# Adding the attention mask with TensorE instead of VectorE ahead of the row maxima, in one stage of a four-layer decoder

## The chip, the cores and the metric

The kernel runs on one core of one Trainium2 chip. The metric is the device time of one execution in microseconds, as a median of several runs. A decoder of four layers is one program of 74,841 instructions; the change touches one of its stages, the second (L0x).

## The reference

The input x has 16 batches of 128 rows and 256 channels. Each layer adds an attention, a cross attention and a feed-forward part to x. The stage in question is the cross attention of layer 0, with 32 heads of 8 channels:

```python
q = hidden @ Wq; k = hidden @ Wk; v = hidden @ Wv      # 32 heads of 8
q = q * cos + rotate_half(q) * sin                     # the same for k
scores = einsum('bhqd,bhkd->bhqk', q, k) / sqrt(8) + attention_mask
w = softmax(scores)
attn = einsum('bhqk,bhkd->bhqd', w, v)
a_scores = einsum('bhqd,bhkd->bhqk', q, adapter @ Wk) / sqrt(8)
attn += tanh(gate) * softmax(a_scores) @ (adapter @ Wv)
x = x + attn @ Wo
```

The mask is -1e9 or 0 and is the same for all heads of a batch. Only the first softmax has it; the second, over the adapter, has none.

## The kernel before

The stage `L0_xattn` handles one batch per turn, in a pipeline over turns (`ring_of_three`: three turns ahead of a loop, four times three turns in the loop, four behind it). In turn b, TensorE computes scores for batch b + 1 ("ahead"), the softmax and the mixing with the values for batch b ("here"), the projections for batch b + 2 ("entering") and the output of batch b - 1 ("behind"). The order of work of each engine is written out by hand in its function `turn`, and semaphores join the engines.

The 32 heads of the two softmaxes make four blocks i = 0 to 3. Blocks 0 and 1 are set s = 0 (keys from x, with the mask), blocks 2 and 3 are set s = 1 (keys from the adapter). Each block has 16 heads: four row groups r of 32 partitions, with four heads each, side by side in the 512 columns of a PSUM bank. `work_bank[r]` is that bank of row group r; its four banks serve both kinds of scores in turn.

For each block the scores are made twice:
- `scores_tensor` (L970) makes them with queries on partitions, four matmuls of 32x128x512. VectorE finds each row's maximum per head from them (`maxima_vector`, L1056). In set 0 it first adds the mask (L1048) into an SBUF tile `masked`, all four banks, and then reduces that tile.
- `shifts_tensor` makes them one turn later with keys on partitions (L985), preceded in set 0 by the transposed mask (`mask_tensor`, L960: 16 matmuls of 32x32x512 against the identity, one group of four for each bank, with a semaphore increment at L957 ahead of each group), and subtracts the maxima with L990. ScalarE then takes the exponential of each bank (L1029).

`wait_free` is the wait ahead of a bank's next use. For `scores_tensor` in a steady turn it waits for ScalarE's exponential of that bank. For `shifts_tensor` it waits by `rows_read`: for set 0 until the addition has read the bank (`masked_ready`), for set 1 until the maximum has (`top_found`).

After block 0's maxima VectorE normalises an old block; after block 1's it splits the maxima (`split_vector`) and rotates the keys (L1359 to L1361), then block 2, later the rotation of the queries and block 3. The sync engine loads each batch's mask twice, plain (64 KB) and transposed in rows (256 KB), three batches ahead.

An fp32 matmul shows as two weight loads and two passes in the trace, so that a mask block of 16 matmuls has 32 of each.

Of the kernel before, what the change touches and what calls it, by code (L numbers as in the profile page):

```python
# [15 lines left out]
C = D // 128  # L16
# [885 lines left out]
class QuadRows:  # L902
# [6 lines left out]
    def __init__(self, ph, weights):  # L909
        kit = ph.kit  # L910
        self.ph, self.kit = ph, kit
        self.headmask, self.rowselect = weights.headmask, weights.rowselect
        self.select = ph.sb("select", [128, self.SLOTS], BF16)
        self.qT = [ph.sb(f"qT{i}", [128, C, 128]) for i in range(self.SETS)]
        self.kT = ph.sb("kT", [128, C, 128])
        self.kM = [[ph.sb(f"kM{i}{s}", [128, C, self.SLOTS, 128]) for s in range(2)] for i in range(self.SETS)]
        self.v = [[ph.sb(f"v{i}{s}", [128, self.H, self.WIDE]) for s in range(2)] for i in range(self.SETS)]
        self.top, self.rest = ph.sb("top", [128, 2, self.H]), ph.sb("rest", [128, 2, self.H])
        self.parts, self.topT = ph.sb("parts", [128, self.ROUNDS, 128], BF16), ph.sb("topT", [128, self.ROUNDS, 128], BF16)
        self.P = ph.sb("P", [128, 2, self.ROWS, 512])  # L920
        self.raw = ph.sb("raw", [128, 2, 512])
        self.masked, self.masked_ready = ph.sb("masked", [128, self.ROWS, 512]), ph.batch_sem("masked_ready", 8)
        self.level = ph.sb("level", [128, 1])
        self.inv = ph.sb("inv", [128, 16])
        self.part = ph.sb("part2", [128, 128])
        self.o, self.oT = ph.sb("o", [128, D]), ph.sb("oT", [128, C, 128])
        self.work_bank, self.raw_bank, self.out_bank = kit.bank[2:6], kit.bank[6], kit.bank[7]
        self.top_out = [kit.bank[s][:, 0:128].bitcast(BF16) for s in range(2)]
        self.y_out = self.out_bank[:, 0:D]
        self.scored, self.top_found, self.shifted, self.p_ready = (ph.batch_sem(n, 16) for n in ("scored", "top_found", "shifted", "p_ready"))  # L930
        self.top_split, self.top_turned, self.topT_ready = (ph.batch_sem(n, 2) for n in ("top_split", "top_turned", "topT_ready"))
        self.mixed, self.raw_ready, self.raw_turned, self.o_part = (
            ph.batch_sem(n, self.ROUNDS) for n in ("mixed", "raw_ready", "raw_turned", "o_part"))
        self.o_turned, self.oT_ready = ph.batch_sem("o_turned"), ph.batch_sem("oT_ready")
        self.made_once, self.masking, self.cleared = ph.sem("heads_made_once"), ph.sem("masking"), ph.sem("heads_cleared")
# [25 lines left out]
                      mask[rows, c, :].unsqueeze(1).to_broadcast([32, 4, 128]), start=True, stop=False,  # L961
                      tile_position=(32 * r, 32 * c))

    def scores_tensor(self, pe, n, i, wait_free):

        s, c = divmod(i, C)
        for r in range(self.ROWS):
            rows = self.rows_of(r)
            wait_free(i, r)
            pe.matmul(self.work_bank[r][:, :], self.qT[n][rows, c, :], self.kM[n][s][rows, c, :, :],  # L970
                      start=True, stop=True).then_inc(self.scored.sem, 1)

    def shifts_tensor(self, pe, n, i, mask_T, wait_free):

# [61 lines left out]
        act.wait_ge(self.top_turned.sem, self.top_turned.after(b, s + 1))  # L1036
        act.copy(self.topT[:, 2 * s:2 * s + 2, :], self.top_out[s]).then_inc(self.topT_ready.sem, 1)

    def maxima_vector(self, dve, b, i, mask):

        s, c = divmod(i, C)
        heads = lambda t: t.rearrange("p (h k) -> p h k", h=4)
        if s == 0:
            if c == 1:
                dve.wait_ge(self.top_found.sem, self.top_found.after(b, 4))
            for r in range(self.ROWS):
                dve.wait_ge(self.scored.sem, self.scored.after(b, 4 * i + r + 1))
                dve.tensor_tensor(heads(self.masked[:, r, :]), heads(self.work_bank[r][:, :]),  # L1048
                                  mask.unsqueeze(1).to_broadcast([128, 4, 128]), ALU.add).then_inc(self.masked_ready.sem, 1)
        for r in range(self.ROWS):  # L1050
            if s == 0:
                dve.wait_ge(self.masked_ready.sem, self.masked_ready.after(b, 4 * i + r + 1))
            else:
                dve.wait_ge(self.scored.sem, self.scored.after(b, 4 * i + r + 1))
            scores = self.masked[:, r, :] if s == 0 else self.work_bank[r][:, :]
            dve.tensor_reduce(self.top[:, s, 16 * c + 4 * r:16 * c + 4 * r + 4], heads(scores), X, ALU.max,  # L1056
                              negate=True).then_inc(self.top_found.sem, 1)

    def rows_read(self, b, i, r):

        done = self.masked_ready if i < C else self.top_found
        return done.sem, done.after(b, 4 * i + r + 1)

    def split_vector(self, dve, b, s, step):

# [42 lines left out]
def L0_xattn(kit):  # L1108
# [5 lines left out]
    with ExitStack() as ctx:  # L1114
# [5 lines left out]
        rope, gate = weights.rope, weights.gate  # L1120
        turned_part = ph.sb("part", [128, C, 128])
        ctxT = ph.sb("ctxT", [128, SETS, C, 128])
        mask_T, mask = ph.sb("mask_T", [128, SETS, 4, 128]), ph.sb("mask", [128, SETS, 128])
        ctx_loaded, mask_loaded = ph.batch_sem("ctx_loaded", 16), ph.batch_sem("mask_loaded", 32)
        dve_own, gated = ph.sem("dve_own"), ph.sem("gated")
        turns = ph.sem("turns")
        (normed, turned, xT_ready, q_made, k_made, y_made, q_ready, kT_ready, k_ready, ck_ready, y_read) = (
# [6 lines left out]
        def _(sp):  # L1134
# [3 lines left out]
                sp.dma_start(ctxT[:, n:n + 1, :, :], dram["ctxT"][bass.ds(b, 1)].rearrange("a (k p) n -> p a k n", p=128)).then_inc(ctx_loaded.sem, 16)  # L1138

            def load_mask(b, n):  # L1140
                sp.dma_start(mask[:, n:n + 1, :], dram["mask"][bass.ds(b, 1)].rearrange("a p n -> p a n")).then_inc(mask_loaded.sem, 16)
                sp.dma_start(mask_T[:, n:n + 1, :, :], dram["maskrows"][bass.ds(b, 1)].rearrange("a p c n -> p a c n")).then_inc(mask_loaded.sem, 16)

            def replace(b, n):
                sp.wait_ge(ctx_loaded.sem, ctx_loaded.after(b + SETS - 1))
# [23 lines left out]
        def _(pe):  # L1169
            weights.wait(pe)  # L1170

            def turn(b, n, at_b):
# [4 lines left out]
                def score_free(i, r):  # L1177
                    if here and i >= 1:
                        pe.wait_ge(at.p_ready.sem, at.p_ready.after(b, 4 * (i - 1) + r + 1))
                    elif behind:  # L1180
                        pe.wait_ge(at.p_ready.sem, at.p_ready.after(b - 1, 12 + r + 1))
                    elif here:
                        pe.wait_ge(at.top_found.sem, at.top_found.after(b, 12 + r + 1))
                    elif i >= 1:
                        pe.wait_ge(*at.rows_read(b + 1, i - 1, r))

                def shift_free(i, r):
                    if ahead:
                        pe.wait_ge(*at.rows_read(b + 1, i, r))
                    elif i >= 1:  # L1190
                        pe.wait_ge(at.p_ready.sem, at.p_ready.after(b, 4 * (i - 1) + r + 1))
                    else:
                        pe.wait_ge(at.p_ready.sem, at.p_ready.after(b - 1, 12 + r + 1))

                def scores(i):
                    if i == 0:
                        pe.wait_ge(q_ready.sem, q_ready.after(b + 1))
                        pe.wait_ge(k_ready.sem, k_ready.after(b + 1))
                        pe.wait_ge(ck_ready.sem, ck_ready.after(b + 1))
                    at.scores_tensor(pe, ahead_n, i, score_free)  # L1200

                def shifts(i):
                    if i % C == 0:
                        pe.wait_ge(at.topT_ready.sem, at.topT_ready.after(b, i // C + 1))
                    if i == 0:
                        pe.wait_ge(mask_loaded.sem, mask_loaded.after(b))
                    at.shifts_tensor(pe, here_n, i, mask_T[:, here_n, :, :], shift_free)

                if at_b == -1:
                    pe.wait_ge(at.made_once, at.MADE + 1)  # L1210
# [136 lines left out]
        def _(dve):  # L1347
# [21 lines left out]

            def turn(b, n, at_b):  # L1370
                here, behind, ahead, entering = 0 <= at_b < B, 1 <= at_b <= B, 0 <= at_b + 1 < B, at_b + 2 < B
                ahead_n, enter_n = (n + 1) % SETS, (n + 2) % SETS

                def maxima(i):
                    if i == 0:
                        dve.wait_ge(mask_loaded.sem, mask_loaded.after(b + 1))
                    at.maxima_vector(dve, b + 1, i, mask[:, ahead_n, :])

                if ahead:
                    maxima(0)  # L1380
                step.restart()
                if at_b + 3 < B:
                    dve.wait_ge(turned.sem, turned.after(b + 2))
# [8 lines left out]
                    leaving.finish(dve, step)  # L1392
                    leaving.first(dve)
                if ahead:
                    maxima(1)
                    at.split_vector(dve, b + 1, 0, step)
                if entering:
                    rotate(b + 2, bank[0], k_made, 2, at.kT, kT_ready)
                if ahead:
                    maxima(2)  # L1400
                if entering:
                    spread_keys(b + 2, enter_n)
                if behind:
# [7 lines left out]
                if entering:  # L1411
                    rotate(b + 2, bank[1], q_made, 0, at.qT[enter_n], q_ready)
                if ahead:
                    maxima(3)
                if here:
                    at.normalize_vector(dve, b, 1, gate, step)
                if ahead:
# [2759 lines left out]
def layout(inputs):  # L4177
# [22 lines left out]
    arrays["L1_xattn_wkx"], arrays["L1_xattn_wvx"] = np.ascontiguousarray(wx[:, :1024]), np.ascontiguousarray(wx[:, 1024:])  # L4200
    ctx, mask = arrays.pop("ctx_2048"), arrays.pop("mask_Bx1xSxS_fk0")[:, 0]
    arrays["ctx"], arrays["ctxT"] = ctx, np.ascontiguousarray(ctx.transpose(0, 2, 1))
    mask_T = np.tile(mask.transpose(0, 2, 1).reshape(B, 4, 32, S).transpose(0, 2, 1, 3), (1, 4, 1, 1))
    arrays["mask"], arrays["maskrows"] = np.ascontiguousarray(mask), np.ascontiguousarray(mask_T)
    arrays.update(constants())
    return arrays

# [13 lines left out]
```

## Time and profile before

| | |
|---|---|
| Median of 3 runs | 3611.16 us (3610.52 to 3613.82) |
| The profiled execution's own time | 3611.16 us |
| Its span | 3609.4 us |
| TensorE, VectorE, ScalarE busy | 2951.6, 2413.3, 1623.4 us |
| Mean granted clock of TensorE | 0.92 of full speed |
| Stage L0x, 124 to 672 us | 548 us, TensorE busy 518.6, VectorE 395.8 |

PE is TensorE's matmuls and PEld its weight loads, DVE is VectorE, ACT is ScalarE, SP the sync engine. Matmul ends are modelled, so that start times are what can be compared. A number in brackets at the end of a row is idle time of that engine just before, with the instruction that ended it.

### The profile page before, as it was taken

The page shows a single profiled execution, that of the slowest core. Times are in us where ns is not written, and L with a number is a line of the kernel's source. Part 1 is how long each engine was busy: PE and PEld are TensorE (multiplying, and loading weights), DVE is VectorE, ACT ScalarE, POOL GpSimd, SP SyncE. Part 2 cuts the span into 40 slices and gives each one's busy share as a digit, 9 for nine tenths or more (in the row PEclk, how much of TensorE's full clock was granted, in tenths as well). Part 3 has the DMA queues.
Part 4 walks back from the last instruction along what each step waited for, and adds up shares of the span by engine and source line. Part 5 has one row for each costly group of instructions (what it writes and reads, how often), then busy time and mean ns, then how long its engine had stood idle before and what let it go on. Part 6 is the DMA issues. An engine that isn't in the chain of part 4 may idle for free. (4 is left out here: it accounts for less than half of the span.)

```text
span 3609.4 us, 74841 instructions
## 1 busy us (share of the span) xinstructions
PE 2951.6 (82%) x27311; PEld 2117.5 (59%) x27312; DVE 2413.3 (67%) x6299; ACT 1623.4 (45%) x4064; POOL 372.1 (10%) x461
## 2 busy tenths in 40 slices
PE   7799999544587898999999999468676789976998
PEld 6566666311365556666666666346455767754886
DVE  6777777688677666666766666777686138846663
ACT  2244444477343555555555555222464234422441
POOL 2100000000052111111111111000011000000110
PEclk9899999755698999999999999789998999988999
DMA  3000000000310000000000000300000000011703
GB/s 103 18 18 18 17 13 10 1 0 0 123 47 2 2 1 3 1 1 3 1 1 3 1 1 2 101 1 0 10 10 5 0 0 1 0 31 35 216 33 109
DMA packets 97160, 85.45 MB, mean 24 GB/s; under 512 B 17696, under 2 KB 85984, under 8 KB 96480
## 3 DMA queue, kind: packets, MB, share of 16 engines
q1 hardware_dynamic: 90800, 74.60, 7.1%
q10 hardware_dynamic: 5808, 7.41, 0.6%
q8 instruction: 125, 2.05, 0.2%
q0 software_dynamic: 384, 1.05, 0.1%
q14 instruction: 43, 0.35, 0.0%
HBM read 74.64 MB, written 8.39 MB: 23 GB/s over the span
## 5 line engine op out<-in xcount | busy, mean ns | idle before, releaser
L3190 PE MATMUL bank<-L1w_w,L1x_xqT 128*128 128x512 f32 x640 | 304.5, 599 | 2.1 <-DVE L1x_xqT L3458 2.1
L3464 DVE TENSOR_REDUCE L1x_ssq<-L1x_square 128x4 f32<-128x512 f32 x192 | 131.6, 685 | 185.6 <-ACT L1x_square L3317 179.7
L1029 ACT ACTIVATE L0x_P<-bank,L0x_level 128x512 f32<-128x512 f32 x256 | 154.9, 687 | 140.7 <-PE bank L990 140.7
L890 DVE TENSOR_TENSOR x_sb<-x_sb,bank 128x256 f32 (+1 forms) x112 | 47.0, 419 | 229.9 <-PE bank L208 187.1
L3416 POOL TENSOR_TENSOR L1x_square<-L1x_square,L1x_total 128x512 f32<-128x512 f32 x128 | 133.0, 1039 | 603.8 <-DVE L1x_total L3492 603.8
L3341 ACT ACTIVATE L1x_square<-bank,L1x_top 128x128 f32<-128x128 f32 x512 | 181.6, 374 | 20.3 <-DVE L1x_top L3486 20.3
L3251 PE MATMUL bank<-L1w_wp,L1x_catb 128*128 128x256 bf16 x1536 | 188.4, 273 | 0.1
L3317 ACT ACTIVATE L1x_square<-bank 128x512 f32<-128x512 f32 x192 | 114.8, 598 | 147.0 <-PE bank L3190 147.0
L3190 PEld LDWEIGHTS bank<-L1w_w,L1x_xqT 128*128 128x128 f32 x640 | 115.4, 192 | 99.5 <-issue 95.2
L3347 ACT COPY L1x_PT<-bank 128x512 f32<-128x512 f32 x128 | 75.9, 593 | 215.5 <-PE bank L3234 215.5
L3251 PEld LDWEIGHTS bank<-L1w_wp,L1x_catb 128*128 128x128 bf16 x1536 | 150.2, 98 | 35.3 <-issue 17.1
L3329 ACT ACTIVATE L1x_hatT<-bank,L1w_affine 128x512 f32<-128x512 f32 x192 | 148.0, 771 | 33.0 <-PE bank L3212 33.0
L3243 PE MATMUL bank<-L1x_PT,L1x_v 128*128 128x256 f32 x512 | 140.3, 398 | 26.9 <-ACT L1x_PT L3347 26.8
L3224 PEld LDWEIGHTS bank<-L1x_hatT 128*128 128x128 f32 x1024 | 136.4, 197 | 12.4 <-ACT L1x_hatT L3329 7.2
L3496 DVE TENSOR_TENSOR L1x_yc<-bank,L1w_smooth 128x512 bf16<-128x512 f32 x128 | 88.0, 688 | 79.6 <-PE bank L3243 79.5
L3472 DVE TENSOR_TENSOR L1x_hat<-bank,L1x_inv 128x512 f32<-128x512 f32 x192 | 129.5, 682 | 16.7 <-PE bank L3212 16.7
L3224 PE MATMUL bank<-L1x_hatT 128*128 128x128 f32 x1024 | 139.4, 280 | 0.0
L3212 PEld LDWEIGHTS bank<-ident,L1x_hat 128*128 128x128 f32 x768 | 88.9, 142 | 85.1 <-DVE L1x_hat L3472 50.1
L191 PE MATMUL bank<-ident,xn 128*128 128x128 f32 x288 | 64.7, 309 | 90.1 <-DVE xn L183 32.7
L3486 DVE TENSOR_REDUCE L1x_top<-bank 128x4 f32<-128x512 f32 x128 | 86.9, 689 | 64.1 <-PE bank L3224 62.2
L3234 PE MATMUL bank<-ident,L1x_square 128*128 128x128 f32 x512 | 82.4, 284 | 56.8 <-POOL L1x_square L3416 53.8
L970 PE MATMUL bank<-L0x_kM,L0x_qT 32*128 32x512 f32 x512 | 117.3, 648 | 8.7 <-issue 6.6
(658 smaller groups left out, 7384.8 us busy)
## 6 DMA issues: line engine op xcount, KB each, us to landing
L3f_wgu<-in_L_ffn_Wg SPq DMA_DIRECT2D x8, 704.0 KB, 9.6
L3f_wgu<-in_L_ffn_Wu SPq DMA_DIRECT2D x8, 704.0 KB, 10.7
L0x_mask_T<-in_maskrows SPq DMA_DIRECT2D x16, 256.0 KB, 3.0
L1a_wp_quarter<-in_L_xattn_wproj SPq DMA_DIRECT2D x4, 1024.0 KB, 5.7
L3x_ctxT<-in_ctxT SPq DMA_DIRECT2D x32, 128.0 KB, 2.1
L3f_wd<-in_L_ffn_Wd SPq DMA_DIRECT2D x8, 512.0 KB, 9.7
turned_sends<-L3r_sendT ACTq DMA_DIRECT2D x16, 256.0 KB, 2.1
L3e_sends<-turned_sends SPq DMA_DIRECT2D x16, 256.0 KB, 3.1
```

What stands on the lines that cost most here:

```text
L970: pe.matmul(self.work_bank[r][:, :], self.qT[n][rows, c, :], self.kM[n][s][rows, c, :, :], start=True, stop=True).then_inc(self.scored.sem, 1)
L1029: act.activation(self.P[:, i % 2, r, :], self.work_bank[r][:, :], ACT.Exp, bias=self.level[:, :]).then_inc(self.p_ready.sem, 1)
L3190: last = pe.matmul(made_bank[n % 4][:, :], inputs(SOURCE[n], k), w[:, k, 4 * n:4 * n + 4, :], start=(k == 0), stop=(k == C - 1))
L3224: last = pe.matmul(score_bank[m % 3][:, j * 128:(j + 1) * 128], hatT[:, q, :], hatT[:, k, :], start=True, stop=True)
L3243: last = pe.matmul(mix_bank[m % 2][:, j * 128:(j + 2) * 128], v[:, g, :], PT[:, m % 2, j * 128:(j + 2) * 128], start=True, stop=True)
L3251: last = pe.matmul(y_bank[:, 0:D], catb[:, m % 3, j * 128:(j + 1) * 128], wp[:, 4 * m + j, i, :], start=(m == 0 and j == 0 and i == 0), st ...
L3317: act.activation(square[:, (n + 2) % 3, :], made_bank[n % 4][:, :], ACT.Square).then_inc(squared.sem, 1)
L3329: act.activation(hatT[:, 4 * n:4 * n + 4, :], flip_bank[n % 2][:, :], ACT.Identity, scale=affine[:, 0, KIND[n]:KIND[n] + 1], bias=affine[: ...
L3341: last = act.activation(P[:, m % 3, j * 128:(j + 1) * 128], score_bank[m % 3][:, j * 128:(j + 1) * 128], ACT.Exp, bias=top[:, h:h + 1], ac ...
L3416: pool.tensor_tensor(rows, rows, total[:, 4 * m:4 * m + 4].unsqueeze(2).to_broadcast([128, 4, 128]), ALU.mult).then_inc(shared.sem, 1)
L3464: dve.tensor_reduce(ssq[:, 4 * n:4 * n + 4], square[:, (n + 2) % 3, :].rearrange("p (h e) -> p h e", h=4), X, ALU.add).then_inc(sum_ready. ...
L3472: dve.tensor_tensor(hat[:, n % 2, :].rearrange("p (h e) -> p h e", h=4), made_bank[n % 4][:, :].rearrange("p (h e) -> p h e", h=4), part.u ...
```

## The change

The mask of set 0 is added in PSUM by TensorE, in both kinds of scores. `scores_tensor` issues the 16 mask matmuls first, for all four banks, and the score matmuls then accumulate onto them. VectorE's additions and the tile `masked` go, and all maxima are read from PSUM. A bank is free for the next user when its maximum has been found, in all blocks. Mask and transposed mask arrive in one load of 512 KB, both in the layout of row groups, and TensorE waits for it ahead of block 0's scores.

```diff
-    def scores_tensor(self, pe, n, i, wait_free):
+    def scores_tensor(self, pe, n, i, mask, wait_free):
         s, c = divmod(i, C)
+        if s == 0:
+            for r in range(self.ROWS):
+                wait_free(i, r)
+                self.mask_tensor(pe, mask, r)
         for r in range(self.ROWS):
             rows = self.rows_of(r)
-            wait_free(i, r)
+            if s == 1:
+                wait_free(i, r)
             pe.matmul(self.work_bank[r][:, :], self.qT[n][rows, c, :], self.kM[n][s][rows, c, :, :],
-                      start=True, stop=True).then_inc(self.scored.sem, 1)
+                      start=(s == 1), stop=True).then_inc(self.scored.sem, 1)
...
-    def maxima_vector(self, dve, b, i, mask):
+    def maxima_vector(self, dve, b, i):
         s, c = divmod(i, C)
-        heads = lambda t: t.rearrange("p (h k) -> p h k", h=4)
-        if s == 0:
-            if c == 1:
-                dve.wait_ge(self.top_found.sem, self.top_found.after(b, 4))
-            for r in range(self.ROWS):
-                dve.wait_ge(self.scored.sem, self.scored.after(b, 4 * i + r + 1))
-                dve.tensor_tensor(heads(self.masked[:, r, :]), heads(self.work_bank[r][:, :]),
-                                  mask.unsqueeze(1).to_broadcast([128, 4, 128]), ALU.add).then_inc(self.masked_ready.sem, 1)
         for r in range(self.ROWS):
-            if s == 0:
-                dve.wait_ge(self.masked_ready.sem, self.masked_ready.after(b, 4 * i + r + 1))
-            else:
-                dve.wait_ge(self.scored.sem, self.scored.after(b, 4 * i + r + 1))
-            scores = self.masked[:, r, :] if s == 0 else self.work_bank[r][:, :]
-            dve.tensor_reduce(self.top[:, s, 16 * c + 4 * r:16 * c + 4 * r + 4], heads(scores), X, ALU.max,
+            dve.wait_ge(self.scored.sem, self.scored.after(b, 4 * i + r + 1))
+            dve.tensor_reduce(self.top[:, s, 16 * c + 4 * r:16 * c + 4 * r + 4],
+                              self.work_bank[r][:, :].rearrange("p (h k) -> p h k", h=4), X, ALU.max,
                               negate=True).then_inc(self.top_found.sem, 1)
-
-    def rows_read(self, b, i, r):
-        done = self.masked_ready if i < C else self.top_found
-        return done.sem, done.after(b, 4 * i + r + 1)
...
-                sp.dma_start(mask[:, n:n + 1, :], dram["mask"][bass.ds(b, 1)].rearrange("a p n -> p a n")).then_inc(mask_loaded.sem, 16)
-                sp.dma_start(mask_T[:, n:n + 1, :, :], dram["maskrows"][bass.ds(b, 1)].rearrange("a p c n -> p a c n")).then_inc(mask_loaded.sem, 16)
+                sp.dma_start(mask[:, n:n + 1, :, :, :], dram["maskrows"][bass.ds(b, 1)].rearrange("a p i c n -> p a i c n")).then_inc(mask_loaded.sem, 16)
...
                 def shift_free(i, r):
                     if ahead:
-                        pe.wait_ge(*at.rows_read(b + 1, i, r))
+                        pe.wait_ge(at.top_found.sem, at.top_found.after(b + 1, 4 * i + r + 1))
...
+                        pe.wait_ge(mask_loaded.sem, mask_loaded.after(b + 1))
-                    at.scores_tensor(pe, ahead_n, i, score_free)
+                    at.scores_tensor(pe, ahead_n, i, mask[:, ahead_n, 0, :, :], score_free)
```

`shifts_tensor` takes its mask from the same tile; VectorE no longer waits for the mask's load.

## Rows read from the trace of the kernel before

**Rows 1.** The page: span, then busy time and instructions per engine.
```profile
span 3609.4 us, 74841 instructions
PE 2951.6 (82%) x27311; PEld 2117.5 (59%) x27312; DVE 2413.3 (67%) x6299; ACT 1623.4 (45%) x4064; POOL 372.1 (10%) x461
```
**Rows 2.** Busy by stretch: length, PE, PEld, DVE, ACT, POOL; clock, DMA share, GB/s.
```profile
124.00:672.00 548.00, 518.64 (x7862) 358.94 (x7862) 395.82 (x929) 244.55 (x482) 6.33 (x14) 0.97 0.06 16
...
326.18:358.12 31.94, 31.56 (x493) 22.07 (x492) 24.40 (x57) 15.19 (x31) 0.00 (x0) 1.00 0.06 16
```
**Rows 3.** Waits, 210 to 600 us: total, times, longest.
```profile
DVE L0x_part L1359 <- PE bank L199: 29.5, 24, 1.3
...
PEld bank L970 <- ACT L0x_P L1029: 11.4, 46, 0.3
PEld bank L985 <- DVE L0x_top L1056: 11.3, 36, 0.3
```
**Rows 4.** Tile L0x_masked, whole run: ns min/median/max, first and last start.
```profile
L1048 DVE TENSOR_TENSOR L0x_masked<-bank,L0x_mask x128: 679/681/694, 145.5 to 630.4; 128x512 f32<-128x512 f32 x128
L1056 DVE TENSOR_REDUCE L0x_top<-L0x_masked x128: 673/676/680, 147.9 to 632.7; 128x4 f32<-128x512 f32 x128
```
**Rows 5.** Timeline of TensorE, first part of one turn: start, us, engine, line.
```profile
326.18 2.15 PE L970 MATMUL bank<-L0x_kM,L0x_qT 32*128 32x512 f32 x8
...
327.21 0.29 PEld L970 LDWEIGHTS bank<-L0x_kM,L0x_qT 32*128 32x128 f32 x2 [0.28 <-ACT L0x_P L1029]
...
328.26 0.20 PEld L191 LDWEIGHTS bank<-ident,xn 128*128 128x128 f32 x2 [0.76 <-issue]
...
330.54 1.57 PE L960 MATMUL bank<-L0x_mask_T,ident 32*32 32x512 f32 x32
...
331.02 0.18 PEld L960 LDWEIGHTS bank<-L0x_mask_T,ident 32*32 32x32 f32 x8
...
332.04 1.17 PE L985 MATMUL bank<-L0x_qT,L0x_kM 32*128 32x128 f32 x32
```
**Rows 6.** Lines L957 and L960 in that mask block.
```profile
L957 PEldq EVENT_SEMAPHORE  x4: 51/51/51, 330.0 to 330.9; - x4
...
L960 PE MATMUL bank<-L0x_mask_T,ident x32: 584/588/612, 330.5 to 331.5; 32*32 32x512 f32 x32
```
**Rows 7.** Timeline, block 1 of the same turn.
```profile
334.94 2.11 PE L970 MATMUL bank<-L0x_kM,L0x_qT 32*128 32x512 f32 x8
...
335.93 0.29 PEld L970 LDWEIGHTS bank<-L0x_kM,L0x_qT 32*128 32x128 f32 x2 [0.28 <-ACT L0x_P L1029]
336.09 2.48 DVE L1048 TENSOR_TENSOR L0x_masked<-bank,L0x_mask 128x512 f32<-128x512 f32 x4 [0.91 <-PE bank L970]
...
338.36 1.52 PE L960 MATMUL bank<-L0x_mask_T,ident 32*32 32x512 f32 x32
```
**Rows 8.** Timeline, blocks 2 and 3 of the same turn.
```profile
344.69 2.48 DVE L1056 TENSOR_REDUCE L0x_top<-bank 128x4 f32<-128x512 f32 x4
...
351.14 1.14 PE L970 MATMUL bank<-L0x_kM,L0x_qT 32*128 32x512 f32 x8
...
352.21 0.81 PEld L1010 LDWEIGHTS bank<-L0x_P,L0x_v 128*32 128x32 f32 x32 [0.76 <-issue]
```
**Rows 9.** Timeline of the first batches.
```profile
147.93 2.46 DVE L1056 TENSOR_REDUCE L0x_top<-L0x_masked 128x4 f32<-128x512 f32 x4
...
153.01 2.46 DVE L1056 TENSOR_REDUCE L0x_top<-L0x_masked 128x4 f32<-128x512 f32 x4
...
169.69 2.21 PE L960 MATMUL bank<-L0x_mask_T,ident 32*32 32x512 f32 x32
```
**Rows 10.** Timeline where the loop begins again.
```profile
294.97 1.46 PE L970 MATMUL bank<-L0x_kM,L0x_qT 32*128 32x512 f32 x8 [2.04 <-issue]
296.37 0.44 PE L191 MATMUL bank<-ident,xn 128*128 128x128 f32 x2
```
**Rows 11.** DMA issues, 124 to 672 us: times, KB each, us to landing.
```profile
L0x_mask_T<-in_maskrows SPq DMA_DIRECT2D x16, 256.0 KB, 3.0
```

More of the change, by code:

```diff
@@ L921, in __init__ @@
         self.raw = ph.sb("raw", [128, 2, 512])
-        self.masked, self.masked_ready = ph.sb("masked", [128, self.ROWS, 512]), ph.batch_sem("masked_ready", 8)
         self.level = ph.sb("level", [128, 1])
@@ L1122, in L0_xattn @@
         ctxT = ph.sb("ctxT", [128, SETS, C, 128])
-        mask_T, mask = ph.sb("mask_T", [128, SETS, 4, 128]), ph.sb("mask", [128, SETS, 128])
-        ctx_loaded, mask_loaded = ph.batch_sem("ctx_loaded", 16), ph.batch_sem("mask_loaded", 32)
+        mask = ph.sb("mask", [128, SETS, 2, 4, 128])
+        ctx_loaded, mask_loaded = ph.batch_sem("ctx_loaded", 16), ph.batch_sem("mask_loaded", 16)
         dve_own, gated = ph.sem("dve_own"), ph.sem("gated")
@@ L1184, in score_free @@
                     elif i >= 1:
-                        pe.wait_ge(*at.rows_read(b + 1, i - 1, r))
+                        pe.wait_ge(at.top_found.sem, at.top_found.after(b + 1, 4 * (i - 1) + r + 1))
                 def shift_free(i, r):
                     if ahead:
-                        pe.wait_ge(*at.rows_read(b + 1, i, r))
+                        pe.wait_ge(at.top_found.sem, at.top_found.after(b + 1, 4 * i + r + 1))
                     elif i >= 1:
@@ L1204, in shifts @@
                         pe.wait_ge(at.topT_ready.sem, at.topT_ready.after(b, i // C + 1))
-                    if i == 0:
-                        pe.wait_ge(mask_loaded.sem, mask_loaded.after(b))
-                    at.shifts_tensor(pe, here_n, i, mask_T[:, here_n, :, :], shift_free)
+                    at.shifts_tensor(pe, here_n, i, mask[:, here_n, 1, :, :], shift_free)
                 if at_b == -1:
@@ L1371, in turn @@
                 here, behind, ahead, entering = 0 <= at_b < B, 1 <= at_b <= B, 0 <= at_b + 1 < B, at_b + 2 < B
[L1372 to L1377, printed above, removed]
+                enter_n = (n + 2) % SETS
                 if ahead:
-                    maxima(0)
+                    at.maxima_vector(dve, b + 1, 0)
                 step.restart()
@@ L1394, in turn @@
                 if ahead:
-                    maxima(1)
+                    at.maxima_vector(dve, b + 1, 1)
                     at.split_vector(dve, b + 1, 0, step)
@@ L1399, in turn @@
                 if ahead:
-                    maxima(2)
+                    at.maxima_vector(dve, b + 1, 2)
                 if entering:
@@ L1413, in turn @@
                 if ahead:
-                    maxima(3)
+                    at.maxima_vector(dve, b + 1, 3)
                 if here:
@@ L4202, in layout @@
     arrays["ctx"], arrays["ctxT"] = ctx, np.ascontiguousarray(ctx.transpose(0, 2, 1))
-    mask_T = np.tile(mask.transpose(0, 2, 1).reshape(B, 4, 32, S).transpose(0, 2, 1, 3), (1, 4, 1, 1))
-    arrays["mask"], arrays["maskrows"] = np.ascontiguousarray(mask), np.ascontiguousarray(mask_T)
+    arrays["maskrows"] = in_rows(np.stack([mask, mask.transpose(0, 2, 1)], axis=1))
     arrays.update(constants())
```

## The prediction

> **What bounds the kernel now.** I began with the page: 3609.4 us of span, TensorE busy 82% of it [rows 1]. The profiled execution took 3611.16 us, which is also the median of the three runs, so 1.8 us lie outside the span and the sum below starts from 3611.16. The edit touches one stage, so next I read the busy times by stretch [rows 2]: the stage takes 548 us with TensorE busy 518.6 of them and VectorE 395.8. One turn of its steady loop (batch to batch, 326.18 to 358.12) takes 31.94 us at the full granted clock (1.00, that is 2.4 GHz), with TensorE busy 31.56 and VectorE only 24.40. VectorE therefore has 7.5 us to spare in each turn, and TensorE has next to nothing. A "busy" TensorE also hides its small waits, so I looked at who waits for whom [rows 3]. VectorE waits for TensorE ahead of each rotation of keys and of queries (29.5 us in 24 times, 1.2 us each). TensorE waits for ScalarE's exponentials (11.4 us in 46 times) and for VectorE's maxima (11.3 us in 36 times). The last wait looks like a late VectorE but isn't one: those maxima follow a rotation for which VectorE had itself been waiting on TensorE, so the chain starts at TensorE and an idle VectorE doesn't shorten it.
>
> **What leaves VectorE.** 128 additions of 128x512 at a median of 681 ns [rows 4], 87 us in all, eight a turn, 2.48 us for a group of four. Their maxima were read from SBUF (median 676 ns) and now come from PSUM. The group of four maxima that does so already takes 2.48 us [rows 8] against 2.46 from SBUF [rows 9]: no change. In the steady turn the 4.96 us of relief is slack, because VectorE already waits for TensorE before each rotation; I count it as nothing. Cover there is 1.2 us before each rotation, and this change only widens it.
>
> **What TensorE gains.** Two mask blocks more in each turn, of 16 matmuls 32x32x512 (32 weight loads and 32 passes in the profile). The same block exists twice a turn for the transposed scores. From its start to the next stage of work is 1.50 us (330.54 to 332.04) [rows 5]. Most of this is not issue time: the fourth bank's weight loads begin at 331.02 [rows 5], 0.48 after the first bank's, and the next matmuls follow 1.02 later. The semaphore step ahead of that bank starts about 0.1 earlier, at 330.9 [rows 6]; a held bank is held at this step, so up to 0.1 comes on top.
>
> The score blocks that receive the masks don't run freely. In block 0 of a turn (326.18) the fourth bank is released by ScalarE's exponential and starts at 327.21, and the next work starts at 328.26, 1.05 later [rows 5]. In block 1 it is 335.93 [rows 7], again with about 1.05 behind it. The first three banks' masks need 0.48 in all and fit inside the 1.03 from 326.18 to 327.21 (block 1: 0.99), so they cost nothing there. If the releases all came at once, they would cost their 0.48 too. Behind the last release now stand 0.1 + 1.02 of masks and then all four scores, unheld, which take 1.07 (351.14 to 352.21) [rows 8], where before stood 1.05. Each block costs 1.02 + 1.07 - 1.05 = 1.04, with the semaphore step 1.1. Two blocks: 2.2 us a turn. Bounds: 0 if all hides in the waits for banks, 1.50 + 0.1 each if the issue of the block doesn't overlap the releases.
>
> **The rule of the Trainium skill on packing.** The rows show 1.50 us for 16 tiles whose matmuls are noted at a median of 588 ns, and 1.02 of it lie behind the last bank's first load [rows 5, 6]. The Trainium skill (TensorE: Matmul & The Clock Gate, Measured speedup vs the span model) says that packed tiles together take one matmul's duration and about 4 ns for each further tile. By it, as an estimate, only some 0.6 us would stand behind the last release and the two blocks would cost 1.2 us a turn, where the rows give 2.2. The sum goes by the rows.
>
> **The waits that move.** A bank of scores used to be free for the next user after its addition; now it is free after its maximum, and the maxima start later, since no score is complete before all masks are in. Followed through one turn:
> - Transposed masks of block 0. Scores start at 327.21 + 1.1 = 328.3. The first is readable 1.15 later (334.94 to 336.09) [rows 7], and four maxima take 2.48: 331.95, with 0.05 to 0.1 for the signal 332.0. TensorE needs the fourth bank at 331.02 + 1.1 = 332.1. It just fits: 0.
> - Transposed masks of block 1. Scores start at 335.93 + 1.1 + 1.1 = 338.15, readable at 339.3, the last maximum done at 341.8, signalled at 341.9. TensorE wants the fourth bank at 338.36 + 0.48 + 2.2 = 341.05 [rows 7]. It waits 0.85 more, 0.9 rounded. Before, the fourth addition ended at 336.09 + 2.48 = 338.57, in time for 338.84.
> Behind this wait in TensorE's queue stand the transposed scores of block 1, the key projections and score blocks 2 and 3, and ScalarE's second group of exponentials waits for them; nothing later makes up for it. VectorE, later by the same amount, still reaches each rotation before TensorE does.
> Sum: 2.2 + 0.9 = 3.1 us for a steady turn.
>
> **The other turns.** Sixteen batches are scored. In the first one VectorE is the slower side: its additions and maxima follow each other without a gap, and the maxima of block 1 end at 153.01 + 2.46 = 155.47 [rows 9]. There the change gains. Block 0's maxima end at 150.39 now, and about 2.45 - 1.50 = 0.95 earlier after, at 149.45; block 1's then at 149.45 + 1.1 + 1.15 + 2.48 = 154.2, a gain of 1.2 us. The second batch pays 3.1 and some 0.4 more, because TensorE is slower there (the mask block at 169.69 takes 2.21 us [rows 9], that at 330.54 takes 1.57 [rows 5]). Together +2.3. The 14 others give 14 x 3.1 = 43.4. Three times, where the loop begins again, TensorE has stood still for 2 us without a releaser in the profile; its banks are long free by then and block 0 takes only 1.40 (294.97 to 296.37) [rows 10]; there masks and scores take 3 x 0.24 + 1.02 + 1.07 = 2.8, 1.4 instead of 1.1: +0.9 in all. The total is 2.3 + 43.4 + 0.9 = 46.6, say 47 us.
>
> **Loads.** One load of 512 KB replaces one of 64 KB and one of 256 KB. That of 256 KB landed 3.0 us after issue [rows 11]. TensorE now needs it at the scores, one turn sooner than before, still more than a turn (31.94 us) behind its issue. Even at twice the time it costs nothing; the sync queue has one issue less to make. The bound if cover failed is 3 us, once per batch.
>
> **Rivals.**
> - Cheaper masks: where the banks come one by one, only the last bank's own matmul (0.59) [rows 6] stands behind its release and the scores follow at once. A block then costs 0.59 + 1.07 - 1.05 = 0.6, and with the wait of 0.9 a turn costs 2.1: 14 x 2.1 + 1.3 + 0.9 = 31.6, 3643 us. Against it speaks the 1.02 behind the last bank. This is the packing rule of the Trainium skill (TensorE: Matmul & The Clock Gate) at work in this kernel.
> - Dearer: releases of banks slip too, so that each block costs its whole 1.5 and the first transposed masks, which had only 0.1 us of margin, wait as well: 1.5 + 1.5 + 0.9 + 0.4 = 4.3 a turn, 62 in all, 3673 us. The margin of 0.1 speaks for it, the calm repetition of the turns against it.
> - Hidden: TensorE's waits for banks (about 1 us in each of the two blocks) swallow the masks, and the new order of waits costs nothing. Then only the 1.2 us at the start are left: 3610 us. It needs the scores of the first banks to run between the masks, but all masks are issued first.
> - Faster: VectorE sets the turn after all, through its maxima. Then, with these waits as bound, TensorE's 11.3 us of waits for maxima (36 in the 12 turns of that view, 14 us over the stage) leave along with the 1.2 at the start while the masks hide: 3596 us. It decides where VectorE stops waiting for the rotation's projections; now it waits 1.2 us there each time, so the case would need that row to be wrong.
> - The edit does what it says in every case: the additions are gone from the code.
>
> **How the numbers follow.** Forecast 0.68, 3650 to 3667 us (per turn 2.6 to 3.6); cheaper masks 0.09; dearer 0.12; hidden 0.06, faster 0.03; 0.02 for something else. The time is 3611.16 + 47 = 3658 us, +1.3%. Leaving out hidden, faster and most of dearer gives a range of 3638 to 3670. A measurement of this kernel tells 0.2%, 7 us, from no change: faster 0.03, within 0.06, slower 0.91.
>
> **What would show it.** A steady turn of about 35 us instead of 31.94. Four mask blocks in it; about 1.0 us between the last bank's mask loads and the scores; scores at 1.07 from start to next. VectorE about 4.9 us less busy per turn. A wait of TensorE for the maxima ahead of the second transposed mask block, near 0.9, and none to speak of ahead of the first. VectorE waiting longer, not shorter, for projections. The prediction is wrong if the two new blocks take clearly less than 1 us each over before, if the turn keeps 32 us, or if the other stages move by more than 2 us.

## The result, and the profile after

The changed kernel takes 3670.28 us as a median of four runs (3666.87 to 3672.94), against 3611.79 for the kernel before (four runs, 3610.52 to 3613.82). The ratio is 1.0162, with a 95% interval of 1.0146 to 1.0178: 58.5 us slower. The forecast was 3658 with a range up to 3670. The direction was right, and so were the steps of a steady turn; the prices of the three turns at the loop's start and of the last scored batch were too low.

Two lines of the page answer to [rows 1]:

```profile
span 3667.4 us, 76638 instructions
PE 3012.6 (82%) x28335; PEld 2124.4 (58%) x28336; DVE 2337.3 (64%) x6171; ACT 1624.9 (44%) x4064; POOL 372.6 (10%) x461
```

VectorE's busy time fell by 76 us and TensorE's rose by 61. TensorE has 1024 matmuls more, 2 x 32 for each of 16 batches. The stage and one steady turn, by stretch, answer to [rows 2]:

```profile
124.00:727.00 603.00, 574.08 (x8886) 361.78 (x8886) 320.04 (x800) 244.79 (x482) 6.33 (x14) 0.97 0.06 20
...
347.09:382.31 35.22, 34.84 (x560) 22.24 (x556) 19.66 (x49) 15.21 (x30) 0.00 (x0) 1.00 0.06 20
```

A steady turn has grown from 31.94 to 35.22 us at the full granted clock, and VectorE is busy for 19.66 of it instead of 24.40. The stage has grown from 548 to 603 us, so nearly all of the loss is in it. The timeline of the first part of that turn answers to [rows 5 and 7] (start, length, engine, line; L959 are masks of either kind, L974 the scores, L989 the transposed scores, L1048 VectorE's maxima):

```profile
346.07 0.18 PEld L959 LDWEIGHTS bank<-L0x_mask,ident 32*32 32x32 f32 x8 [0.40 <-issue]
347.09 0.31 PEld L974 LDWEIGHTS bank<-L0x_kM,L0x_qT 32*128 32x128 f32 x8 [0.84 <-issue]
...
348.16 0.20 PEld L191 LDWEIGHTS bank<-ident,xn 128*128 128x128 f32 x2 [0.76 <-issue]
...
350.43 0.61 PEld L959 LDWEIGHTS bank<-L0x_mask,ident 32*32 32x32 f32 x32 [0.20 <-issue]
351.88 0.98 PEld L989 LDWEIGHTS bank<-L0x_qT,L0x_kM 32*128 32x128 f32 x32 [0.84 <-issue]
...
357.10 0.31 PEld L974 LDWEIGHTS bank<-L0x_kM,L0x_qT 32*128 32x128 f32 x8 [0.84 <-issue]
...
358.26 2.49 DVE L1048 TENSOR_REDUCE L0x_top<-bank 128x4 f32<-128x512 f32 x4 [3.23 <-PE bank L974]
...
359.55 0.30 PEld L959 LDWEIGHTS bank<-L0x_mask,ident 32*32 32x32 f32 x16 [0.17 <-issue]
360.26 0.18 PEld L959 LDWEIGHTS bank<-L0x_mask,ident 32*32 32x32 f32 x8 [0.42 <-issue]
360.86 0.18 PEld L959 LDWEIGHTS bank<-L0x_mask,ident 32*32 32x32 f32 x8 [0.42 <-issue]
361.88 0.98 PEld L989 LDWEIGHTS bank<-L0x_qT,L0x_kM 32*128 32x128 f32 x32 [0.84 <-issue]
```

Each step can be read here. From the last bank's mask loads to the scores there are 347.09 - 346.07 = 1.02 us, and the scores take 348.16 - 347.09 = 1.07. The transposed masks of block 0 run without a wait (one group of 32 at 350.43). Those of block 1 come bank by bank, 0.60 apart at the end (360.26, 360.86), which is the pace of VectorE's maxima, and the fourth bank is 1.31 behind the first instead of 0.48.

What the prediction didn't see lies where turns are not steady. The first is the loop's start. The timeline of the first of the three answers to [rows 10]:

```profile
306.52 1.84 PE L959 MATMUL bank<-L0x_mask,ident 32*32 32x512 f32 x32 [2.31 <-issue]
308.29 0.77 PE L974 MATMUL bank<-L0x_kM,L0x_qT 32*128 32x512 f32 x1
309.24 2.08 PE L974 MATMUL bank<-L0x_kM,L0x_qT 32*128 32x512 f32 x7 [0.18 <-issue]
311.26 0.69 PE L191 MATMUL bank<-ident,xn 128*128 128x128 f32 x2
```

The masks take 1.77 us (306.52 to 308.29), close to the 1.74 forecast for a start, but the scores take 2.97 (308.29 to 311.26) instead of 1.07. The rows by stretch, with the granted clock as the third number from the end, tell most of the reason:

```profile
306.50:308.30 1.80, 1.78 (x33) 0.73 (x33) 0.00 (x0) 0.00 (x0) 0.00 (x0) 1.00 0.05 9
308.30:311.30 3.00, 2.82 (x13) 0.72 (x9) 0.69 (x1) 0.00 (x0) 0.00 (x0) 0.58 0.02 5
311.30:315.40 4.10, 4.10 (x45) 3.45 (x42) 2.30 (x4) 0.37 (x1) 0.00 (x0) 0.50 0.00 0
```

TensorE stands still for 2.3 us at the branch, and soon after it has the lower level of its clock (0.50 is 1.2 GHz). The kernel before also stands still at each start. Behind the first it kept the full clock, behind the second (and the third) it didn't:

```profile
295.00:299.00 4.00, 4.00 (x62) 2.91 (x74) 2.87 (x5) 0.59 (x2) 0.00 (x0) 1.00 0.02 4
...
394.00:397.50 3.50, 3.50 (x42) 3.03 (x41) 3.50 (x7) 0.37 (x1) 0.00 (x0) 0.56 0.00 0
```

The changed kernel has the lower clock behind its first and second start, and the full clock behind its third. Even there the block is slower than forecast: masks 1.77 us (527.56 to 529.33) and scores 1.74 (529.33 to 531.07), 3.5 together instead of 2.8. So the clock is not all of it; what else slows the scores right behind a branch no run here shows.

The second is the last scored batch. It has no projections for a coming batch, so less work lies between the scores and the transposed masks:

```profile
671.08 1.14 PE L974 MATMUL bank<-L0x_kM,L0x_qT 32*128 32x512 f32 x8
672.15 1.08 PE L1014 MATMUL bank<-L0x_P,L0x_v 128*32 128x128 f32 x32
672.31 2.48 DVE L1048 TENSOR_REDUCE L0x_top<-bank 128x4 f32<-128x512 f32 x4 [1.71 <-PE bank L974]
673.16 2.84 PE L959 MATMUL bank<-L0x_mask,ident 32*32 32x512 f32 x32
...
675.93 1.17 PE L989 MATMUL bank<-L0x_qT,L0x_kM 32*128 32x128 f32 x32
```

The masks start 2.08 us after the scores (in a steady turn 350.43 - 347.09 = 3.34), run into the maxima and take 2.77 us (673.16 to 675.93) instead of 1.45.

To sum up the stage I took one mark in every transposed block, four for each batch, the start of its subtractions (L990 before, L994 after). The last marks of the two kernels are

```profile
668.38 0.40 PE L990 MATMUL bank<-L0x_topT,L0x_select 32*128 32x128 bf16 x16
```

```profile
723.50 0.40 PE L994 MATMUL bank<-L0x_topT,L0x_select 32*128 32x128 bf16 x16
```

which are 55.1 us apart. The scores of a batch are made one turn ahead of its marks. By these 64 marks the 55.1 are made of:

| | forecast | measured |
|---|---|---|
| first two batches | +2.3 | +1.5 |
| ten steady turns | 31 (3.1 each) | 32.4 (3.24 each) |
| three turns at the loop's start | 10.2 (3.4 each) | 14.5 (7.5, 4.7 and 2.3) |
| last scored batch | 3.1 | 6.4 |
| block 3 of the turn before it | 0 | 0.4 |
| the stage | 46.6 | 55.1 |

The rest, from the last mark to the end of the span, took 2941.0 us before and 2943.9 after. Over the profiles of before, after, e1 to e7 and e9 it lay between 2941.0 and 2951.0 with no order in it, so I don't count those 2.9 us as the change's. The prediction had named a move of more than 2 us there as a sign that it is wrong; with this variation the sign was too fine to tell anything.

### The profile page after: what moved, and what is told of

Same layout as the page of the kernel before. It is cut to its first block and busy times, and to the rows that moved or that the text cites. A ratio compares the mean times of both kernels' runs of the same rounds, so it can differ in the third digit from the quotient of the medians.

```text
span 3667.4 us, 76638 instructions
## 1 busy us (share of the span) xinstructions
PE 3012.6 (82%) x28335; PEld 2124.4 (58%) x28336; DVE 2337.3 (64%) x6171; ACT 1624.9 (44%) x4064; POOL 372.6 (10%) x461
## 3 DMA queue, kind: packets, MB, share of 16 engines
q0 software_dynamic: 384, 1.05, 0.1%
## 5 line engine op out<-in xcount | busy, mean ns | idle before, releaser
L1048 DVE TENSOR_REDUCE L0x_top<-bank 128x4 f32<-128x512 f32 x256 | 159.1, 684 | 103.2 <-PE bank L974 100.1
L959 PE MATMUL bank<-L0x_mask,ident 32*32 32x512 f32 x2048 | 134.3, 614 | 6.5 <-issue 6.5
```

The source lines that it names most:

```text
L959: pe.matmul(self.work_bank[r][32 * c:32 * c + 32, :], self.kit.ident[rows, rows], mask[rows, c, :].unsqueeze(1).to_broadcast([32, 4, 128]) ...
```

## The experiments

The ratios below are to the kernel before on the same chip and in the same session, where its median was 3614.3 (e1 to e4), 3614.5 (e5 to e8) and 3610.6 us (e9). The changed kernel was timed only for the result, so a difference in microseconds against it is good to a few of them; the marks compare one profile of each kernel.

**e1: VectorE's relief and the new release of banks, without the new masks.** The kernel adds no mask to the scores at all: the new mask matmuls are left out, and the transposed ones read zeros.

```diff
-        if s == 0:
-            for r in range(self.ROWS):
-                wait_free(i, r)
-                self.mask_tensor(pe, mask, r)
         for r in range(self.ROWS):
-            if s == 1:
-                wait_free(i, r)
+            wait_free(i, r)
...
-                      start=(s == 1), stop=True).then_inc(self.scored.sem, 1)
+                      start=True, stop=True).then_inc(self.scored.sem, 1)
...
-    arrays["maskrows"] = in_rows(np.stack([mask, mask.transpose(0, 2, 1)], axis=1))
+    arrays["maskrows"] = in_rows(np.zeros((B, 2, S, S), np.float32))
```

> The changed kernel with the 16 mask matmuls left out of the score blocks, and zeros in place of the mask in the transposed ones; additions gone, maxima from PSUM, banks freed by the maxima: what VectorE's relief and the new order of waits are worth alone. My theory: a steady turn of 31.94 us as before (no wait for maxima ahead of the second transposed masks), some 4 us less at the first batches, 3606 to 3611 us in all. Rival (freeing banks by the maxima costs in itself): turn 32.8, 3623 us. Rival (VectorE set the turn): turn 31 or less, under 3600 us.

Measured: 3612.93 us, ratio 0.9993 (0.9981 to 1.0004), 2 us above the expected 3606 to 3611. A turn by stretch:

```profile
322.96:354.91 31.95, 31.57 (x495) 22.13 (x494) 19.66 (x49) 15.26 (x31) 0.00 (x0) 1.00 0.08 23
```

VectorE is down to 19.66 us, as in the changed kernel, and the turn takes 31.95, as in the kernel before [rows 2]. So 4.7 us less of VectorE's work in each turn are worth nothing, and banks freed by maxima cost nothing as long as the scores aren't late. The gain of the first batches is there by the marks (5.2 us at the first), but 2.2 of it is given back later: 1.95 at the loop's first start, where e1 has the lower clock and the kernel before does not. What is left is within what the measurement can tell. At block 3 of the turn before the last scored batch e1 loses 0.4 us like the changed kernel, so this item of the table isn't the masks'. Both rivals, the one that would have made VectorE the bound and the one with a cost in the release itself, fall.

**e2: shorter maxima.**

```diff
+            keys = 64 if s == 0 else 128
             dve.tensor_reduce(self.top[:, s, 16 * c + 4 * r:16 * c + 4 * r + 4],
-                              self.work_bank[r][:, :].rearrange("p (h k) -> p h k", h=4), X, ALU.max,
+                              self.work_bank[r][:, :].rearrange("p (h k) -> p h k", h=4)[:, :, 0:keys], X, ALU.max,
```

(VectorE's maxima leave out half of the keys of set 0. The mask is zeros as in e1, but its matmuls stay.)

> The changed kernel with maxima of set 0 taken over 64 of the 128 keys and zeros in place of the mask. Each of these maxima takes about 0.42 us instead of 0.62, so the fourth bank is free some 0.8 us sooner. My theory (TensorE waits 0.9 us a turn for the maxima ahead of block 1's transposed masks): steady turn 34.3 to 34.4 instead of 35.2, about 3657 us. Rival (the second block's masks cost 2 us by themselves): turn 35.2, 3670 us.

Measured: 3656.99 us, ratio 1.0121 (1.0101 to 1.0140), 13 us less than the changed kernel (16.5 by the last marks). VectorE and TensorE around the transposed masks of block 1:

```profile
351.60 1.42 DVE L1049 TENSOR_REDUCE L0x_top<-bank 128x4 f32<-128x256 f32 x4 [3.23 <-PE bank L974]
```

```profile
352.89 0.37 PEld L959 LDWEIGHTS bank<-L0x_mask,ident 32*32 32x32 f32 x24 [0.17 <-issue]
353.41 0.18 PEld L959 LDWEIGHTS bank<-L0x_mask,ident 32*32 32x32 f32 x8 [0.15 <-issue]
```

Four maxima take 1.42 instead of 2.49, the fourth bank is 0.52 behind the first instead of 1.31, and by the marks 0.7 to 0.9 us leave nine of the ten steady turns at exactly this block, and 1.06 the tenth. The wait for the maxima is shown, and its price is the forecast's 0.9. In the last scored batch 1.71, 1.06 and 1.60 us leave at its first three blocks, so what the forecast missed there was the same wait, at two more places.

**e3 and e4: no loop, kernel before and changed kernel.** The same edit in both:

```diff
-    for b in range(-2, 1):
-        turn(b, b % 3, b)
-    with eng.Fori(0, (B - 4) // 3) as t:
-        for i in (1, 2, 3):
-            turn(t * 3 + i, i % 3, i)
-    for b in range(B - 3, B + 1):
+    for b in range(-2, B + 1):
         turn(b, b % 3, b)
```

> The kernel before with the stage's 12 looped turns written out on all engines, so that no engine branches. The three turns in which the loop begins again cost 1.4, 3.2 and 3.2 us more than others in the trace of before (two turns each against 63.9), 7.8 in all. My theory (the stand of 2 us and a TensorE at half clock after it come from the branch): 3604 us. Rival (the stand is a refill of instructions that comes anyway): 3611 us.

> The changed kernel with the same turns written out. In its trace the three pairs of turns at the loop's start take 75.9, 74.9 and 72.5 us against 70.2 of others, 12.7 in all. My theory (the loop's start costs the changed kernel some 5 us more than the kernel before, since the masks run there at the half clock): 3657 us, 53 above the kernel before without loop. Rival (the distance has nothing to do with the loop): 58 above it, as with the loop.

Measured: 3605.91 us for e3, ratio 0.9978 (0.9968 to 0.9988), and 3657.24 for e4, ratio 1.0128 (1.0108 to 1.0148). The loop of e4 by stretch:

```profile
185.00:640.00 455.00, 449.92 (x7234) 286.64 (x7233) 254.56 (x634) 198.67 (x393) 0.00 (x0) 1.00 0.07 21
```

The granted clock is 1.00 throughout, and no stand of 2 us is left. Where the loop used to start again the marks show 5.8, 4.8 and 2.4 us less than in the changed kernel (13.0), and 1.6, 3.5 and 3.4 less than in the kernel before (8.5). So the three starts cost the changed kernel 4.5 us more, which is about the 4.3 that the forecast lacks in its third term: without branches the same three turns of e4 cost 10.1 us over those of e3, and the forecast had 10.2. Not all of the 4.5 need be the masks'. Which starts get the lower clock differs from profile to profile (the second and third before, the first and second after, all three in e1 and e2), and the first one alone, where only the changed kernel has it, gives 4.2 of the 4.5. The Trainium skill (Runtime: NRT & Kernel Launch, Instruction fetch mechanics) says that branching breaks the sequential prefetch of instructions. The trace agrees in that the stands of 2.0 to 2.3 us go with the branches.

The second half of the expectation did not come out. The distance of e4 to e3 is 55.4 us by the marks, no less than with the loop: the last mark comes 12.2 us earlier without the loop in the kernel before and 11.9 in the changed one. The other turns of the kernel before gained more from the missing loop than those of the changed one (0.4 and 0.2 us each), the last scored batch of e4 costs 1.0 more than the changed kernel's, and e4's first mark comes 2.4 us later, of which 2.2 lie before the stage's first matmul (130.66 against 128.47). The medians are 51 us apart, but the intervals of the two ratios allow 43 to 65 and don't tell 53 from 58.

**e5 and e6: bf16 masks, in the changed kernel and in the kernel before.** GpSimd copies each loaded mask into a bf16 tile, and the mask matmuls use it with the bf16 identity. In the kernel before VectorE adds the same bf16 mask. (The edit shown is e5's.)

```diff
-            pe.matmul(self.work_bank[r][32 * c:32 * c + 32, :], self.kit.ident[rows, rows],
+            pe.matmul(self.work_bank[r][32 * c:32 * c + 32, :], self.kit.identb[rows, rows],
...
+            for b in range(B):
+                pool.wait_ge(mask_loaded.sem, mask_loaded.after(b))
+                if b >= SETS:
+                    pool.wait_ge(at.shifted.sem, at.shifted.after(b - SETS, 8))
+                pool.tensor_copy(maskb[:, b % SETS, :, :, :], mask[:, b % SETS, :, :, :]).then_inc(mask_cast.sem, 1)
```

> The changed kernel with all four mask blocks of a turn in bf16 (GpSimd copies each loaded mask to bf16; identity in bf16): one pass of a mask matmul instead of four at the same 512 columns, the same tiles and changes of tile. My theory (the 1.02 us behind the last bank are 0.85 of passes of the fp32 matmul and little else): each block is 0.64 shorter behind its last bank, the wait for the maxima stays, the turn is 2.6 shorter, 32.6 instead of 35.2, and the whole about 3632 us. Rival (what counts is the change of tile mode and emptying the array): the turn stays above 34.5, over 3660 us.

> The kernel before with its two transposed mask blocks in bf16 and the same bf16 mask added by VectorE. My theory: 2 x 0.64 us less a turn, 30.7 instead of 31.94, 20 us over 16 batches: 3591 to 3594 us, faster than both kernels. Rival (a freed TensorE runs into the additions on VectorE): the second transposed block waits for the additions and only 0.64 a turn is won, 3602 us.

Measured: 3633.69 us for e5, ratio 1.0056 (1.0039 to 1.0072), and 3585.14 for e6, ratio 0.9921 (0.9904 to 0.9937). One score block of e5 and its turn by stretch:

```profile
334.00 0.13 PEld L959 LDWEIGHTS bank<-L0x_maskb,identb 32*32 32x32 bf16 x4 [0.45 <-issue]
334.03 0.40 PE L959 MATMUL bank<-L0x_maskb,identb 32*32 32x512 bf16 x4 [0.18 <-ACT L0x_P L1033]
334.35 1.14 PE L974 MATMUL bank<-L0x_kM,L0x_qT 32*128 32x512 f32 x8
```

```profile
325.92:358.21 32.29, 30.86 (x494) 21.30 (x493) 19.66 (x49) 15.20 (x30) 1.04 (x1) 1.00 0.08 22
```

From the last bank's mask loads to the scores there are 0.35 us instead of 1.02, and the turn is 2.9 shorter (2.6 expected). The tiles and the changes of tile are the same as before; what shrank is the matmul itself, which the trace notes twice in fp32 (588 ns each) and once in bf16 (384 ns). So of the 1.02 some 0.67 were the fp32 matmul's, and the change of tile can be no more than the 0.35 left. This bears on the packing rule of the Trainium skill (TensorE: Matmul & The Clock Gate, Measured speedup vs the span model), one matmul's duration and about 4 ns for each further tile. Counted with one noted fp32 matmul it gave 0.6 behind the last bank, and both one after the other would give 1.2; the measured 1.02 lies between, so in fp32 the rule does not replace the row. In bf16, as an estimate, it gives 0.40 for the last bank's four tiles, and the trace agrees with 0.35.

e6 shows the use of it. Its turn takes

```profile
316.66:346.97 30.31, 29.92 (x462) 21.51 (x461) 24.41 (x57) 15.23 (x31) 0.85 (x2) 1.00 0.06 17
```

30.31 us, 1.6 less than in the kernel before, where 1.28 was expected, with VectorE's additions untouched. The whole came 6 us below the expected 3591 to 3594. The expectation had counted only the 0.64 behind the last bank; an unheld mask block from its start to the next work fell from 1.50 us to 0.61 (321.03 to 321.64).

**e7: bf16 masks and no loop in the kernel before, the fastest version.** The edits of e3 and e6 together.

> The kernel before with bf16 masks and with the looped turns written out. If both gains stand apart: 8 us less than with bf16 masks alone, 3584 us. Rival (the shorter blocks leave the sequencer no time, so that instruction supply becomes the bound): no better than with the loop.

Measured: 3577.68 us, ratio 0.9894 (0.9878 to 0.9911), 7.5 us less than e6. The gains add up; it beats both kernels, the changed one by 93 us.

**e8: each bank's scores right behind its masks.**

```diff
-        if s == 0:
-            for r in range(self.ROWS):
-                wait_free(i, r)
-                self.mask_tensor(pe, mask, r)
         for r in range(self.ROWS):
             rows = self.rows_of(r)
-            if s == 1:
-                wait_free(i, r)
+            wait_free(i, r)
+            if s == 0:
+                self.mask_tensor(pe, mask, r)
```

> The changed kernel with each bank's score matmul right behind that bank's masks, instead of all masks first. By the rival that would hide the masks in the waits for banks, the turn falls toward 32 and the whole toward 3615 us. My theory (tiles of different shape do not run side by side, each bank then takes 1.0 of masks and about 1 of scores by itself): each block takes 6 to 8 us instead of 3.1, the turn is 41 to 45, the whole 3760 to 3830 us.

Measured: 3993.22 us, ratio 1.1047 (1.1025 to 1.1069). The timeline of one block, and two stretches of it:

```profile
367.42 1.06 PE L959 MATMUL bank<-L0x_mask,ident 32*32 32x512 f32 x8
368.41 1.12 PE L971 MATMUL bank<-L0x_kM,L0x_qT 32*128 32x512 f32 x2
369.46 1.32 PE L959 MATMUL bank<-L0x_mask,ident 32*32 32x512 f32 x8
...
374.57 2.07 PE L971 MATMUL bank<-L0x_kM,L0x_qT 32*128 32x512 f32 x2
376.57 1.93 PE L959 MATMUL bank<-L0x_mask,ident 32*32 32x512 f32 x8
```

```profile
367.42:370.00 2.58, 2.58 (x20) 0.59 (x18) 0.68 (x2) 2.58 (x8) 0.00 (x0) 1.00 0.00 0
372.70:382.30 9.60, 9.60 (x54) 2.78 (x53) 2.98 (x8) 0.00 (x0) 0.00 (x0) 0.50 0.00 0
```

Nothing overlaps from bank to bank: masks 0.99, scores 1.05, next bank. The Trainium skill (TensorEngine Tiling (Array Packing), Key Properties) says that changing the tiling mode drains TensorE, and the trace agrees. The idea of masks hidden between the scores of other banks is gone. The expectation was still too low, because the granted clock fell to 0.50 and each pair of masks and scores took 3.9 us. The clock falls twice in every steady turn of e8, each time some banks into a block of masks and scores, after TensorE had been noted as busy without a gap. That it is the work on one bank at a time which lowers it fits this, but no run separates it.

**e9: bf16 masks and no loop in the changed kernel.** The edits of e4 and e5 together.

> The changed kernel with bf16 masks and with the looped turns written out. With the loop its trace holds TensorE at the half clock for 23.8 us of the stage's loop (three stretches, one behind each branch), and the three turns there take 40.6, 39.5 and 39.8 us against 32.3. My theory (the stand of 2 us at each branch and the half clock behind it are both the loop's): no stretch at the half clock, every turn near 32.2, 23 us less than with the loop, 3610 us. Rival (the half clock comes from TensorE's lighter work with bf16 masks): stretches stay, over 3625 us.

Measured: 3611.57 us, ratio 1.0000 (0.9990 to 1.0009), 22 us less than e5. The loop's stretch in e5 and in e9:

```profile
185.00:600.00 415.00, 382.15 (x5974) 263.44 (x5971) 238.46 (x594) 184.76 (x364) 12.48 (x12) 0.97 0.07 21
```

```profile
185.00:600.00 415.00, 395.76 (x6345) 273.13 (x6340) 250.37 (x628) 196.88 (x389) 12.49 (x12) 1.00 0.07 21
```

The lower clock went with the loop, not with the lighter masks: without branches it is 1.00 for the whole stretch. The changed kernel with both cures is only as fast as the kernel before without any.

## Why the prediction was right and wrong, point by point

- **VectorE's relief is worth nothing in a steady turn.** Right (e1: 31.95 us with 4.7 us less of VectorE).
- **A score block with masks costs 1.1 more.** Right, a little low. The parts 1.02 and 1.07 are in the rows after, and steady turns show 1.05 to 1.28 at this step. A steady turn came to 3.24 instead of 3.1, which is 1.4 us over ten turns.
- **The first transposed masks just fit.** Right in a steady turn: they start at 350.43 and are not held.
- **The second wait 0.9 for the maxima.** Right (fourth bank 1.31 behind the first instead of 0.48; e2).
- **First batches.** 1.5 instead of 2.3. Their gain was a little larger.
- **Three starts of the loop at 0.3 above a steady turn.** Wrong, and one of the two terms that failed. I priced masks and scores there at the full clock and at the pace of the middle of a turn (2.8 us), on the pattern of the one start of the kernel before that keeps the full clock [rows 10]; its two others already had the lower one. Measured, the three cost 14.5 us instead of 10.2. Masks and scores took 4.7 and 4.6 us at the first two, with the clock at 0.50 for much of the time, and 3.5 at the third at the full clock. e4 takes the branches away and with them the low clock. The term 3 x 0.24 for the first banks' masks has no row behind it, but the masks' 1.77 at two of the starts bears it out.
- **"The 14 others give 14 x 3.1".** Wrong for the last of the 14, the other term. It cost 6.4. I had worked out that the first transposed masks have a margin of 0.1 us and did not ask in which turn the work that gives this margin is missing. It is the last scored batch, which has no projections, and there TensorE also waits for the maxima at the first and the third block, which are free elsewhere. Shorter maxima take 4.4 of the 6.4 away (e2).
- **The range.** Its upper end came from leaving out most of the dearer case. The stage alone puts the sum at 3611.2 + 55.1 = 3666, inside; the measured median lay another 4 us above, which is about how much the rest of the kernel differs from one execution to another. That variation belonged in the range and wasn't there. The forecast's own case is also added up loosely: 3.6 a turn gives 3665 by its terms, not 3667.
- **Rivals.** Cheaper masks didn't happen, as the 1.02 stayed; only with bf16 masks is it 0.35. The hidden and the faster case are ruled out by e8 and e1. The dearer case named slipping releases, and the steady turns show none. Its other part, that the first transposed masks wait as well, came true in the last scored batch alone. That the measured loss lies between forecast and dearer case is therefore not half a hit for it.

Why the clock fell at the first start of the changed kernel and not at that of the kernel before, after stands of 2.3 and 2.0 us, stays open: no run was made that changes only the length of the stand. The masks are not needed for it, as e1 without them has the lower clock behind all three starts, for about 3 us each. Nor does a longer stand alone decide it: the changed kernel kept the full clock after one of 2.08 us, and e1 lost it after one of 1.96.

## What to carry to other kernels

Work taken from an engine that waits anyway gains nothing, and the engine that receives it pays the time that stands behind the last release, here 1.0 us for each block. When a buffer is freed by a later step than before, look for the turn with the least work between (the first, the last, the one behind a branch) and price it by itself. A mask that is 0 or very negative doesn't need fp32 in a matmul: bf16 took 0.7 us off each score block (e5) and 0.8 us off each transposed block (e6), and made the kernel before 0.8% faster.

## What the runs showed of the hardware

- A taken branch of the loop went with 2.0 to 2.3 us of standing still on TensorE in the kernel before and the changed one, and behind two of three starts in each with a stretch at the lower clock (0.65 on average over 9.7 us at the changed kernel's first). Written out, the 12 turns saved 8 us in the kernel before, 13 in the changed one and 22 in the changed one with bf16 masks, by the medians (12.2, 11.9 and 23.0 by the last marks).
- The granted clock fell to 0.50 in e8 while TensorE was noted as 100% busy, with one 32-row group at work at a time. TensorE's being noted as busy did not keep the clock up there.
- GpSimd's copy of a mask of 128x1024 from fp32 to bf16 took 1.04 us, and VectorE's busy time in a turn stayed at 19.66 us beside it (e5).
